# Edge-order tables stored chunk by chunk, with the carry between partitions put into 128 rows

**Profile.** How to read it: one execution, slowest core, us unless ns; L and a number is a source line. 1 busy time by engine, 2 the same in 40 slices (tenths; PEclk the granted TensorE clock), 3 DMA queues, 4 the chain that set the end, 5 groups by cost and what they waited for, 6 DMA issues and landing times. The chain is left out here.

```text
span 7217.8 us, 60077 instructions
## 1 busy us (share of the span) xinstructions
PE 3391.3 (47%) x11892; PEld 1929.7 (27%) x11892; DVE 4246.3 (59%) x9678; ACT 1237.5 (17%) x2818; POOL 4273.4 (59%) x3924
## 2 busy tenths in 40 slices
PE   1777676767211111128840002215531115999999
PEld 0444444444111111115530001102210113444444
DVE  7998898888755555546651123335665654444443
ACT  1434333433100000000000000000000002333333
POOL 1777777777688888877747757747745772000000
PEclk9999999999999999999999999999999999777777
DMA  5222222222222222210011111122216662111110
GB/s 208 52 52 54 52 52 52 54 52 51 58 32 31 31 31 38 31 7 11 11 24 7 6 23 7 7 42 13 13 8 161 128 122 82 46 51 46 51 46 27
DMA packets 610279, 337.16 MB, mean 47 GB/s; under 512 B 489000, under 2 KB 573954, under 8 KB 608951
## 3 DMA queue, kind: packets, MB, share of 16 engines
q1 hardware_dynamic: 386832, 257.54, 12.8%
q0 software_dynamic: 169344, 55.81, 9.6%
q10 hardware_dynamic: 54054, 23.29, 1.2%
HBM read 190.08 MB, written 152.49 MB: 47 GB/s over the span
## 5 line engine op out<-in xcount | busy, mean ns | idle before, releaser
L550 PE MATMUL p_w<-att_ef,att_w 17*128 17x512 f32 x784 | 704.1, 1075 | 401.4 <-DMA att_ef<-in_ef_t 329.4
L764 POOL DMA_INDIRECT l_nodes<-ms_total,ms_to x392 | 617.0, 1574 | 134.5 <-issue 120.8
L795 PE MATMUL p_ms<-one_only,ms_same_before 128*128 128x49 bf16 x392 | 85.7, 219 | 1071.1 <-DVE ms_same_before L884 1071.1
L506 POOL DMA_INDIRECT att_xdr<-in_x,att_xdi x392 | 500.4, 1277 | 119.5 <-issue 119.5
L497 POOL DMA_INDIRECT att_xsr<-x_and_h,att_xsi x392 | 409.7, 1045 | 267.4 <-DMA att_xsi<-in_src_s 148.6
L1305 POOL DMA_INDIRECT final_nodes<-fs_rows,fs_idx x392 | 404.0, 1031 | 253.5 <-DMA fs_rows<-t3c_rows 133.6
L515 POOL DMA_INDIRECT att_nodes<-att_rows,att_end x392 | 456.0, 1163 | 127.1 <-issue 125.4
L1124 POOL DMA_INDIRECT gf_rows<-t_rows,gf_idx x392 | 373.4, 952 | 193.3 <-issue 125.0
L1124 POOL DMA_INDIRECT g_rows<-t3b_rows,g_idx x392 | 372.3, 950 | 186.1 <-issue 125.3
L749 POOL DMA_INDIRECT ms_a<-att_nodes,ms_idx x392 | 396.4, 1011 | 138.5 <-issue 104.6
L1124 POOL DMA_INDIRECT g_rows<-t3a_rows,g_idx x392 | 372.3, 950 | 170.7 <-issue 124.2
(11 more groups left out here) (282 smaller groups left out, 8436.1 us busy)
## 6 DMA issues: line engine op xcount, KB each, us to landing
final_nodes<-att_zeros SPq DMA_DIRECT2D x98, 512.0 KB, 2.7
ng_f<-final_nodes SPq DMA_DIRECT2D x56, 896.0 KB, 4.5
ms_srow<-in_src_rows SPq DMA_DIRECT2D x28, 896.0 KB
x_and_h<-ft_row ACTq DMA_DIRECT2D x14, 896.0 KB, 3.6
att_pen<-pen_row SPq DMA_DIRECT2D x98, 128.0 KB, 3.3
t3c_rows<-y SPq DMA_DIRECT2D x1, 12544.0 KB
fs_rows<-t3c_rows SPq DMA_DIRECT2D x28, 448.0 KB
nb_a<-att_nodes SPq DMA_DIRECT2D x28, 252.0 KB
```

What stands on the lines that cost most here:

```text
L506: nc.gpsimd.indirect_dma_start(out=xd_rows[:, k, t, :], out_offset=None, in_=io["x"][:, :], in_offset=bass.IndirectOffsetOnAxis(ap=xd_idx[ ...
L550: mm = nc.tensor.matmul(p_w[u][:, q, :], weights[:, (2 * q + u) * P:(2 * q + u + 1) * P], ef[:, k, :], start=True, stop=True)
L764: nc.gpsimd.indirect_dma_start(out=d["a1"][:, :], out_offset=bass.IndirectOffsetOnAxis(ap=to_idx[:, g, t:t + 1], axis=0), in_=total[:, g, ...
```

**Old kernel.**

- time, median of 3: 7210.77 us (7209.69 to 7217.3)
- profiled execution, span: 7217.8 us
- busy: GpSimd, VectorE, TensorE, ScalarE: 4273.4, 4246.3, 3391.3, 1237.5 us

**Task.**

```python
# layer 3: one 16x16 matrix per edge
weights = (edge_attr @ edge_w + edge_b).reshape(-1, OUT_DIM, IN_DIM)
msg = jnp.einsum('eoi,ei->eo', weights, x[src])
out = x @ root_w + root_b
out = out.at[dst].add(msg)
# layer 4: three of these, 16 -> 32 -> 64 -> 128 columns, with relu, then three dense layers
h = x @ W
msg = h[src] * norm[:, None]
out = jax.ops.segment_sum(msg, dst, num_segments=n_nodes)
return out + b
```

**Change tried.** The scans are made chunk by chunk in all four stages, each starting from the last column of the chunk before, and each chunk is stored to its table as soon as it is scanned. At the end of a stage GpSimd gathers the one row of each partition in which the carried run ends, VectorE adds the carry to it, and GpSimd scatters it back; rows inside a run, and partitions with nothing to mend, are left alone. `setup` computes the row numbers. `STEPS_GF` goes from 14 to 16.

```diff
-def run_on(nc, st, sums, starts_not, c, W):
-
-    at = cols(0, G) if isinstance(c, int) and c == 0 else cols(c * G - 1, G + 1)
+def run_on(nc, eng, sums, starts_not, c, W, summed):
+
+
+    at = cols(c * G, G)
     for w in range(W):
-        st.did(nc.vector.tensor_tensor_scan(sums[:, at, w], starts_not[:, at], sums[:, at, w], 0.0, ALU.mult, ALU.add))
+        before = 0.0 if isinstance(c, int) and c == 0 else sums[:, cols(c * G - 1, 1), w]
+        nc.vector.tensor_tensor_scan(sums[:, at, w], starts_not[:, at], sums[:, at, w], before, ALU.mult, ALU.add).then_inc(summed, 1)
+    eng.wait_ge(summed, (c + 1) * W)
+
+
+def keep_sums(sp, table, sums, c, W, summed, stored):
+
+
+    sp.wait_ge(summed, (c + 1) * W)
+    sp.dma_start(table[1:EP + 1, :].rearrange("(p t) w -> p t w", p=P)[:, cols(c * G, G), :], sums[:, cols(c * G, G), :]).then_inc(stored, DMA)
...
+    def mend(self, core, pool, table, W, stored, fix_got, fixed, fix_put):
+
+
+        nc = self.nc
+        pool.wait_ge(stored, EC * DMA)
+        settle(core, pool)
+        nc.gpsimd.indirect_dma_start(
+            out=self.fix[:, 0:W], out_offset=None, in_=table[:, :],
+            in_offset=bass.IndirectOffsetOnAxis(ap=self.fix_from[:], axis=0)).then_inc(fix_got, DMA)
+        pool.wait_ge(fixed, 1)
+        nc.gpsimd.indirect_dma_start(
+            out=table[:, :], out_offset=bass.IndirectOffsetOnAxis(ap=self.fix_to[:], axis=0),
+            in_=self.fix[:, 0:W], in_offset=None, bounds_check=EP, oob_is_err=False).then_inc(fix_put, DMA)
+        pool.wait_ge(fix_put, DMA)
...
         st.did(v.tensor_copy(self.into[:, 0:W], psum[:, P:P + W]))
         st.wait()
+        if fix_got:
+            eng.wait_ge(fix_got, DMA)
+            v.tensor_tensor(self.fix[:, 0:W], self.fix[:, 0:W], self.into[:, 0:W], ALU.add).then_inc(done, 1)
+            return
...
...
# setup
+            st.did(nc.vector.tensor_reduce(led[:], lanes.head[:], AX.X, ALU.add))
...
+            st.did(nc.vector.tensor_copy(lanes.fix_from[:], row[:]))
+            st.did(tt(lanes.fix_to[:], row[:], led[:], ALU.add))
...
# edge_layer, SyncE
                     sp.wait_ge(w_in, (2 * i + k) * NW)
                     sp.dma_start(ea[:, k], io["ea_t"][:, cols(a, G), :]).then_inc(ea_in[k], DMA)
-            sp.wait_ge(sums_in, D)
-            sp.dma_start(d["t2"][1:EP + 1, :].rearrange("(p t) w -> p t w", p=P), sums[:]).then_inc(stored, DMA)
-            sp.wait_ge(stored, DMA)
+                    if not isinstance(i, int):
+                        keep_sums(sp, d["t2"], msg, 2 * i + k - 2, D, sums_in, stored)
+            for k in range(2):
+                keep_sums(sp, d["t2"], msg, EC - 2 + k, D, sums_in, stored)
+            sp.wait_ge(stored, EC * DMA)
...
# edge_layer, GpSimd, after the gathers (the other three stages likewise)
+            lanes.mend(core, pool, d["t2"], D, stored, fix_got, fixed, fix_put)
...
# edge_layer, VectorE, at the end of messages(), and after the loop
                 st.end_pass()
+                run_on(nc, v, msg, m["starts_not"], c, D, sums_in)
...
-            for w in range(D):
-                last.did(nc.vector.tensor_tensor_scan(sums[:, :, w], m["starts_not"][:], msg[:, :, w], 0.0, ALU.mult, ALU.add))
-            lanes.vector(last, sums, D, True, p_lane, lanes_ready, lanes_turned, sums_in)
+            lanes.vector(last, msg, D, True, p_lane, lanes_ready, lanes_turned, fixed, fix_got)
...
# gcn_first, SyncE (gcn_next likewise, in place of the store of the whole table)
+            for i, _ in passes(sp, LOOP):
+                for k in range(2):
+                    keep_sums(sp, d["t3a"], sums, 2 * i + k, D, sums_in, stored)
+            sp.wait_ge(stored, EC * DMA)
...
# gcn_first, VectorE, at the end of a chunk; its scan over all columns after the loop goes
                     st.did(tt(y0[:, at, :], h[:], over(dinv[:, at], D), ALU.mult))
-                    st.wait()
+                    st.did(tt(sums[:, at, :], h[:], over(dinv[:, at], D), ALU.mult))
+                    st.wait()
+                    run_on(nc, v, sums, m["starts_not"], c, D, sums_in)
```

More of the change, by code:

```diff
@@ L141, in __init__ @@
         self.no_end = sb("no_end", [4 * D, P])
+        self.fix = sb("lane_fix", [P, 4 * D])
+        self.fix_from, self.fix_to = sb("lane_fix_from", [P, 1], I32), sb("lane_fix_to", [P, 1], I32)
     def tensor(self, pe, W, forward, psum, lanes_ready, lanes_turned):
@@ L150, in tensor, with vector @@
                             self.ident[0:W, 0:W]).then_inc(lanes_turned, 1)
-    def vector(self, st, sums, W, forward, psum, lanes_ready, lanes_turned, done):
+    def mend(self, core, pool, table, W, stored, fix_got, fixed, fix_put):
[10 more added lines that the diff above has]
+        pool.wait_ge(fix_put, DMA)
+    def vector(self, st, sums, W, forward, psum, lanes_ready, lanes_turned, done, fix_got=None):
         v, eng = self.nc.vector, st.eng
@@ L218, in setup @@
     from_col = sb("from_col", [P, 1])
+    led, open_, row = sb("led", [P, 1]), sb("led_open", [P, 1]), sb("led_row", [P, 1])
     p_rows, p_col, p_one = ps("p_rows", [4 * D, 2, P]), ps("p_col", [P, 512]), ps("p_one", [P, 512])
@@ L232, in setup @@
         fills += [(flat[:, a:min(a + ZW, flat.shape[1])], min(ZW, flat.shape[1] - a)) for a in range(0, flat.shape[1], ZW)]
-    for name in ("t2", "t3a", "t3b"):
+    for name in ("t2", "t3a", "t3b", "t3c"):
         fills.append((d[name][0:1, :], d[name].shape[1]))
@@ L292, in _ @@
             st.wait()
+            st.did(nc.vector.tensor_reduce(led[:], lanes.head[:], AX.X, ALU.add))
+            st.wait()
+            st.did(nc.vector.scalar_tensor_tensor(open_[:], led[:], float(ET), m["ends_not"][:, ET - 1:ET], ALU.is_equal, ALU.mult))
+            st.did(tt(row[:], led[:], pos_b[:, 0:1], ALU.add))
+            st.did(ts(led[:], led[:], 0.0, None, ALU.is_gt))
+            st.wait()
+            st.did(tt(led[:], led[:], open_[:], ALU.subtract))
+            st.wait()
+            st.did(tt(row[:], row[:], led[:], ALU.mult))
+            st.did(ts(led[:], led[:], -float(FAR), float(FAR), ALU.mult, ALU.add))
+            st.wait()
+            st.did(nc.vector.tensor_copy(lanes.fix_from[:], row[:]))
+            st.did(tt(lanes.fix_to[:], row[:], led[:], ALU.add))
             nc.vector.tensor_copy(bare[:, 0:1], lanes.head[:, ET - 1:ET]).then_inc(bare_in, 1)
@@ L910, in edge_layer @@
     msg = sb("el_msg", [P, ET, D])
-    sums = sb("el_sums", [P, ET, D])
     idx, rows = sb("el_idx", [P, 2, G], I32), sb("el_rows", [P, 2, G, D])
@@ L923, in edge_layer @@
     consts, lanes_ready, lanes_turned, sums_in, stored = sem("el_consts"), sem("el_lanes_in"), sem("el_lanes_turned"), sem("el_sums_in"), sem("el_stored")
+    fix_got, fixed, fix_put = sem("el_fix_got"), sem("el_fixed"), sem("el_fix_put")
     idx_in, got, ea_in, used = two("el_idx_in"), two("el_got"), two("el_ea_in"), sem("el_used")
@@ L1060, in gcn_first @@
     lanes_ready, lanes_turned, sums_in, stored = sem("gf_lanes_in"), sem("gf_lanes_turned"), sem("gf_sums_in"), sem("gf_stored")
+    fix_got, fixed, fix_put = sem("gf_fix_got"), sem("gf_fixed"), sem("gf_fix_put")
     idx_in, got, used = sem("gf_idx_in"), two("gf_got"), sem("gf_used")
@@ L1066, in _ @@
         def _(sp):
-            sp.wait_ge(sums_in, D)
-            sp.dma_start(d["t3a"][1:EP + 1, :].rearrange("(p t) w -> p t w", p=P), sums[:]).then_inc(stored, DMA)
-            sp.wait_ge(stored, DMA)
+            for i, _ in passes(sp, LOOP):
+                for k in range(2):
+                    keep_sums(sp, d["t3a"], sums, 2 * i + k, D, sums_in, stored)
+            sp.wait_ge(stored, EC * DMA)
         @block.gpsimd
@@ L1073, in _ @@
             gather_rows(core, pool, d["t2"], idx, rows, idx_in, used, got)
+            lanes.mend(core, pool, d["t3a"], D, stored, fix_got, fixed, fix_put)
         @block.scalar
@@ L1106, in _ @@
                     st.did(tt(y0[:, at, :], h[:], over(dinv[:, at], D), ALU.mult))
+                    st.did(tt(sums[:, at, :], h[:], over(dinv[:, at], D), ALU.mult))
                     st.wait()
+                    run_on(nc, v, sums, m["starts_not"], c, D, sums_in)
                 st.end_pass()
             last = Steps(v, end_own)
-            for w in range(D):
-                last.did(nc.vector.tensor_tensor_scan(sums[:, :, w], m["starts_not"][:], y0[:, :, w], 0.0, ALU.mult, ALU.add))
-            lanes.vector(last, sums, D, True, p_lane, lanes_ready, lanes_turned, sums_in)
+            lanes.vector(last, sums, D, True, p_lane, lanes_ready, lanes_turned, fixed, fix_got)
 def gather_rows(core, pool, table, idx, rows, idx_in, used, got):
@@ L1158, in gcn_next @@
     consts, lanes_ready, lanes_turned, sums_in, stored = sem(n_ + "consts"), sem(n_ + "lanes_in"), sem(n_ + "lanes_turned"), sem(n_ + "sums_in"), sem(n_ + "stored")
+    fix_got, fixed, fix_put = sem(n_ + "fix_got"), sem(n_ + "fixed"), sem(n_ + "fix_put")
```

(21 more changed lines are left out.)

**Predicted.** GpSimd was taken to pace the edge loops and stand still at the stage ends: 222 us there become 38, saving 184, less 14 in `edge_layer` and 3 in `setup`, net 167: 7211 to about 7044 us, range 7020 to 7085.

**After the run.** New time over old: 0.9861, so faster.

The changed kernel took 7113.94 us, median of four (7102.76 to 7117.43), against 7210.23 us for the kernel before (7206.53 to 7217.3): a ratio of 0.9861, interval 0.9849 to 0.9873. That is 96 us gained; 167 us were forecast. The profiled execution has a span of 7115.4 us beside 7217.8 us.

The account below looks back on a forecast made before the run.

Parts of the forecast that it names:

- the sum: Four stages: 184 us go at the stage ends, less 14 us charged in the loop of `edge_layer`.
- the other three loops, put at nothing: Loops outside `edge_layer`: little is added inside them; `gcn_first` has 14 us of idle VectorE per chunk.
- SyncE's order in `edge_layer`: Loop of `edge_layer`: SyncE waits for scans before loading the next index list; 0.5 us for each of 28 chunks, 14 us.
- The end of a stage: At each of four stage ends: last chunk's store, gather, add and scatter take about 8.5 us, apart from short scans.
- The small store: At each stage end: storing the last chunk takes 2.5 us.
- The fixed part of "some 2 us": Store cost independent of size, read from 10 us for 3.2 MB and 32 us for 12.8 MB.
- the gather: At each stage end: fetching 128 rows takes 2.5 us.
- the scatter: At each stage end: writing 128 rows back takes 3 us.
- A scan was priced at 98 ns: Short scans: 16 at 98 ns, 1.6 us, at the ends of the first two stages and per chunk in `edge_layer`.
- The way to the other side: Gather loops: 112 chunk stores slow gathers by 1.7 us per chunk, 190 us, ending about 7234 us; chance of slower 0.03.
- The 3 us put down for `setup`: In `setup`: the added steps cost 3 us.
- The forecast that storing by chunks takes the whole store off the path: At the four stage ends: only the last chunk's store, 2.5 us, remains in place of storing the whole table.

**Why the prediction was wrong.**

The main cause of what was measured is that the carry is added to 128 rows in place of all columns. The four stages, from the first gather of `edge_layer` to the first gather behind the 64-column stage, took 2293.9 us before and 2202.5 us after. With the whole-table store and the masked add put back beside the new chunk scans the four stages took 2276.5 us, and with only the store whole 2200.4 us: 76.1 us of the 91.4 us that the change took out of these stages. The direction and this mechanism were forecast. The size was not: 96 us of gain and not 167 us. For the four stages the sum had 170 us (184 at the ends, less 14 in `edge_layer`), and 91.4 us were measured. The loop of `edge_layer` accounts for 37 us of the difference, the four ends for 29 us, and the other three loops, put at nothing, for 14 us. The costs that were put too low:

- **SyncE's order in `edge_layer`, sized at 14 us, was 50.6 us.** The prediction saw that SyncE would wait for a chunk's scans before loading the next index list, but charged 0.5 us a chunk. The loop went from 524.1 to 574.7 us, and GpSimd waited 52.8 us for its lists beyond the one wait at the start of the stage that the kernel before has too. With the stores moved back by two chunks, and nothing else changed, the loop took 525.4 us and these waits 2.5 us. The charge failed because the list, some 4 us late, was held against the arrival of the rows at 3448.95. GpSimd needs it earlier than that: in the kernel before it begins the next chunk's gathers at 3447.66, 4.3 us after the list was asked for at 3443.36, and in the changed kernel a list takes 2.6 us from its issue to the first gather by it (3457.74 to 3460.34). That leaves a slack of 1.7 us, and a list that comes 4 us later is some 2.3 us late, an estimate from these rows; measured were 1.8 us a chunk.

```profile
3447.66 0.94 POOL L955 DMA_INDIRECT el_rows<-l_nodes,el_idx  x1 [0.30 <-issue]
```

- **The end of a stage, sized at 8.5 us, was 15.0, 14.6, 15.1 and 15.9 us.** That is 27 us short over four, and 29 us with the dearer scans that stand there in the first two stages. The small store was as forecast: in `gcn_first` the gather that waits for it starts 2.5 us after its issue (4271.82 to 4274.34). (The fixed part of "some 2 us" was misread from the large stores: 10 us for 3.2 MB and 32 us for 12.8 MB leave 2.7 us.) The Trainium skill ("DMA: Bandwidth & Descriptors", Anatomy of one DMA) gives about 2.0 us of fixed cost for a DMA issued from GpSimd; this store was issued from SyncE, and its 2.5 us lie near that. From its start to the add the gather took 3.0 us, where 2.5 was put. What was mis-sized most lies behind the add: 8.7 us from its end to the next stage's first step (4277.52 to 4286.17), where 3 us were put for the scatter. With the scatter left out only 3.1 us went per end and 5.6 us stayed, while with the whole mending left out the next stage began 3.1 us after the last scan. So an end with the mending in it costs some 5 us that are neither gather, add nor scatter, and the prediction had no term for them. What takes them stays open.
- **A scan was priced at 98 ns, and took 154 to 158 ns.** The old scan starts from a constant, the new one from a column. With a constant put back it fell to 97 to 98 ns and the four stages by 22.9 us. This is a part of the other sums and does not stand beside them. Of it 10.4 us lay in `edge_layer`, 0.9 of them at its end and the rest in the loop, where the scans stand ahead of the index list; in the 32- and the 64-column stage 2.2 and 4.3 us lay between the arrival of the last rows and the end of the last scan.

The way to the other side, that the chunk stores hold up all gather loops, was nearly absent: the loops of `gcn_first` and of the 32-column stage grew by 0.9 and 1.3 us. Only in the 64-column stage, whose loop grew by 11.6 us, did the gathers take 6.3 us longer with the chunk stores than with one whole store; 4.2 us of that loop's growth are its dearer scans behind the last rows. The 3 us put down for `setup` did not show: the first gather behind it came at 135.2 us, after 136.5 us before.

The forecast that storing by chunks takes the whole store off the path was right for the ends: they were 22.2, 21.6, 29.3 and 44.4 us with the whole store and 15.0, 14.6, 15.1 and 15.9 us without, 56.9 us less. The kernel kept nothing of it, and its four stages were 2.1 us longer than with the whole store: 49.6 us went back in the loop of `edge_layer`, nearly all the rest in the 64-column loop. With the stores two chunks later the four stages came to 2151.4 us, 142.5 us below those of before, so the place of the stores in SyncE's order decided a third of what the change was worth.

**What to carry to other kernels.**

When a store is put into the queue that also fetches a loop's next inputs, ask what the store waits for: a wait in front of a prefetch makes the prefetch as late as the slowest producer. Store a chunk that is long finished. A correction to a few rows beats a pass over the table, but price it as a chain of DMAs, each with its landing, and measure what the end of the stage then costs. Here the mending took 12 us at each end, against 12.7 to 62.6 us of masked adding, so that it brought 2.6 and 2.3 us in the two stages of 16 columns, 17.8 us at 32 and 53.4 us at 64. The old price of a short instruction holds only as long as its operands stay of the same kind: a start value from a column in place of a constant made these scans 1.6 times as long.

**What the runs showed of the hardware.**

- A scan over 14 columns took 154 to 158 ns in a row of such scans when its start value came from a column, and 97 to 98 ns from a constant. The Trainium skill ("VectorE: DVE Perf Modes", Scalar operands) says that a scalar operand may be a constant or one value read per partition; it names no difference in price, and here there was one of 57 to 59 ns.
- With a gather by GpSimd and an add by VectorE behind a stage's last store, and no scatter, 5.6 to 6.1 us lay between the end of the add and the next stage's first step. With the last chunk's store as the last DMA, the next stage's first step stood 2.9 to 3.4 us behind the store's issue, landing included.
- One DMA of 128 rows gathered by index at a stage end took 3.0 us from the start of its issue to the instruction that used the rows, at 16 columns, and 3.5 us at 64.
